# Dense queries and keys, one softmax batch for both head groups and sums in four tiles in the front of a vision-transformer kernel

### Which function is being tuned?

```python
h = patches @ W + b; h = concat(cls, h) + pos
q, k, v = split(layernorm(h) @ w_qkv.T)       # 12 heads, d = 16, padded to 64 rows
attn2 = softmax(q * d**-0.5 @ k.T)            # all 32 images (attn1 and attn3 are the same here)
# pseudo-inverse: its scale needs a maximum over ALL images
z = swapaxes(attn2) / (max(col_sums(attn2)) * max(row_sums(attn2)))
for _ in range(6):
    xz = attn2 @ z
    z = 0.25 * z @ (13 I - xz @ (15 I - xz @ (7 I - xz)))
out = attn2 @ (z @ (attn2 @ v)) @ w_proj.T + b_proj
h = h + out; h = h + ffn_block(layernorm(h))
```

### What does the change do?

- Queries and keys are no longer laid out with gaps. The first 128 features (heads 0 to 7) are one full product, the last 64 (heads 8 to 11) are a product of 64 columns, the queries' to rows 0 to 63 and the keys' to rows 64 to 127. The copies out of the accumulator select heads with 0/1 masks: eight query copies a chunk and two of the last four heads' keys on ScalarE, and one product of VectorE (128 x 3 units x tokens) for the first eight heads' keys.
- One softmax batch holds both head groups: 9 batches instead of 18, of 12 or 16 units (three or four images), the large ones over two banks.
- The column sums go to four tiles of 32 rows instead of two of 64. The last batch's product is split between GpSimd and VectorE.
- The banks are assigned anew, transposes go to a free part of the embedding's banks, the clears of banks C0 and C1 are removed and one of another bank (C2) is added, the third own image's U is made ahead of the spread of the maxima, and the four orders are rewritten.
- The host lays the weights and masks out accordingly (384 instead of 512 weight columns).

```diff
-BATCHES = [(0, OWN, g, 0) for g in range(NG)]
+LOW, HIGH = HALF_ROWS
+
+
+WIDE_HEADS = 128 // DH
+LATE_ROWS = D - 128
+UNIT_SLOTS = NG * HU
+
+
+FIRST_IMAGES = 3
+BATCHES = [(0, OWN, 0)]
 for chunk in range(1, len(CHUNKS)):
     first = CHUNKS[chunk][0]
-    for i, n in ((0, OWN), (OWN, CHUNK_IMAGES - OWN)):
-        BATCHES += [(first + i, n, g, chunk) for g in range(NG)]
+    BATCHES += [(first, FIRST_IMAGES, chunk), (first + FIRST_IMAGES, CHUNK_IMAGES - FIRST_IMAGES, chunk)]
+
+
+def one_bank(b):
+    return BATCHES[b][1] < OWN
 
 
 def last_batch(chunk):
-    return max(b for b, batch in enumerate(BATCHES) if batch[3] == chunk)
-
-
-BATCH_UNITS = [n * HALVES for _, n, _, _ in BATCHES]
-UNIT0 = [sum(BATCH_UNITS[:b]) for b in range(len(BATCHES))]
+    return max(b for b, batch in enumerate(BATCHES) if batch[2] == chunk)
+
+
+BATCH_UNITS = [n * NU for _, n, _ in BATCHES]
+UNIT0 = [first * NU for first, _, _ in BATCHES]
 OWN_UNITS = OWN * NU
-
-PAIRS = len(BATCHES) // NG
-SUM_ROWS = 64 + HU * PAIRS
-SUM_COLS = max(BATCH_UNITS) * S
+LAST = len(BATCHES) - 1
+SPLIT = BATCH_UNITS[LAST] // 2
...
+SUM_TILES = 4
+SUM_COLS = max(BATCH_UNITS) // SUM_TILES * S
+
+
+KEY_COPIES = 3
+QUERY_COPIES = UNIT_SLOTS + WIDE_HEADS - NG * HU
...
-        qm = sb("qm", [128, NG, IMAGES, HU, S], scoring)
-        kt = sb("kt", [128, NG, KEY_IMAGES, HALVES, S], scoring)
+        qm = sb("qm", [128, IMAGES, UNIT_SLOTS, S], scoring)
+        kt = sb("kt", [128, KEY_IMAGES, NU, S], scoring)
...
-        emb_bank, qk_bank, tr_bank, sc_bank, cs_bank = bank[0:2], bank[2:4], bank[4], bank[5:7], bank[7]
-
-        u_bank = [sc_bank[0], sc_bank[1], qk_bank[1], cs_bank]
-
-        inv_bank = [bank[0], bank[1], bank[4], qk_bank[0]]
-        spread_max = bank[4][:, 256:512]
+        emb_bank, query_bank, key_bank, cs_bank = bank[0:2], bank[2], bank[3], bank[7]
+
+        first_turn = [bank[4], bank[5]]
+        small_bank, large_banks = bank[4], ps[:, 5:7, :]
+        v_bank = bank[2:4]
+        u_bank = [bank[5], bank[6], bank[4], bank[7]]
+
+        inv_bank = bank[0:4]
+        fill_bank = bank[2]
+        spread_max = bank[3][:, 256:512]
...
-        PE_ORDER = ("E0 E1 E2 T0 W2 T1 E3 Q0 T2 E4 T3 S0 Q1 E5 S1 T4 E6 S2 T5 M0 Q2 M1 E7 S3 T6 E8 S4 T7 M2 "
-                    "Q3 M3 E9 S5 T8 S6 T9 M4 Q4 C0 C1 A0 M5 S7 A1 S8 G0 G1 C3 V0 V1 M6 M7 G2 G3 M8 U0 U1").split()
-
-        DVE_ORDER = ("F0 B0 F1 B1 F2 F3 B2 B3 F4 S0 S1 B4 N0 N1 F5 S2 S3 B5 N2 N3 F6 S4 S5 B6 N4 N5 F7 S6 S7 B7 N6 N7 F8 S8 S9 "
-                     "B8 N8 N9 F9 S10 S11 B9 N10 S12 S13 N11 A0 N12 N13 S14 S15 N14 S16 S17 N15 N16 N17").split()
-
-        ACT_ORDER = ("T0 T1 Q0 T2 T3 X0 X1 Q1 T4 X2 X3 T5 X4 X5 Q2 T6 X6 X7 T7 X8 X9 Q3 T8 X10 X11 T9 X12 X13 Q4 A0 X14 "
-                     "X15 A1 X16 X17 G0 G1 V0 V1 G2 G3 U0 U1").split()
-
-        POOL_ORDER = "R2 R3 R4 C0 N0 N1 R5 N2 N3 R6 N4 N5 R7 N6 N7 R8 N8 N9 R9 N10 N11 N12 N13 N14 N15 N16 N17".split()
+        PE_ORDER = ("E0 E1 E2 T0 W2 T1 E3 T2 Q0 E4 T3 S0 Q1 E5 T4 S1 S2 T5 M0 Q2 E6 E7 T6 S3 S4 T7 M1 M2 "
+                    "Q3 E8 E9 T8 S5 S6 T9 M3 M4 Q4 A0 A1 M5 M6 S7 S8 C2 C3 G0 G1 V0 V1 M7 G2 G3 M8 U0 U1 U2").split()
+
+        DVE_ORDER = ("F0 B0 F1 B1 F2 B2 F3 K0 B3 F4 S0 B4 K1 F5 N0 B5 S1 S2 K2 N1 F6 N2 B6 F7 B7 S3 S4 K3 N3 A0 "
+                     "F8 N4 B8 F9 B9 S5 S6 N5 K4 N6 S7 S8 N7 N8").split()
+
+        ACT_ORDER = ("T0 T1 T2 Q0 K0 T3 Q1 K1 X0 T4 T5 X1 X2 Q2 K2 T6 T7 X3 X4 Q3 K3 T8 X5 T9 X6 Q4 K4 A0 A1 "
+                     "X7 X8 G0 G1 V0 V1 G2 G3 U0 U1").split()
+
+        POOL_ORDER = "R2 R3 C0 R4 R5 N0 N1 R6 N2 R7 N3 R8 N4 R9 N5 N6 N7 N8".split()
...
             def qk(chunk):
-                first, n, t0, nt_ = CHUNKS[chunk]
-                cs = slice(cols(t0).start, cols(t0 + nt_ - 1).stop)
+                cs = chunk_cols(chunk)
                 width = cs.stop - cs.start
                 if chunk == 0:
                     pe.wait_ge(qk1_in, QK1_IN)
                     pe.wait_ge(btok_sb, 1)
 
-                pe.wait_ge(xt_sb, t0 + nt_)
+                pe.wait_ge(xt_sb, sum(CHUNKS[chunk][2:]))
+
+                def wide_heads(dst, c0):
+
+                    for k in range(2):
+                        last = mm(dst[:, 0:width], wqk1t[k][:, c0:c0 + 128], xt[:, k, cs], start=(k == 0), stop=(k == 1))
+                    return last
+
+                if chunk >= 1:
+
+                    pe.wait_ge(q_sb, QUERY_COPIES * chunk)
+                wide_heads(query_bank, 0)
+                if chunk >= 1:
+
+                    pe.wait_ge(k_sb, KEY_COPIES * chunk)
+                for k in range(2):
+                    for kind, (dst, rows) in enumerate(((query_bank, LOW), (key_bank, HIGH))):
+                        last = mm(dst[rows, width:2 * width], wqk1t[k][:, kind * D + 128:(kind + 1) * D], xt[:, k, cs],
+                                  start=(k == 0), stop=(k == 1))
+                        if k == 1 and kind == 0:
+                            last.then_inc(qk_ps, 1)
+                wide_heads(key_bank, D).then_inc(qk_ps, 1)
+
+            def scores(b):
+
+                first, n, chunk = BATCHES[b]
+
+                pe.wait_ge(q_sb, QUERY_COPIES * (chunk + 1))
+                pe.wait_ge(k_sb, KEY_COPIES * (chunk + 1))
+                if b == 1:
+                    pe.wait_ge(cls_done, 2)
+                if b >= 2:
+
+                    pe.wait_ge(sub_done, b - 1)
                 for g in range(NG):
-                    if chunk >= 1:
-
-                        pe.wait_ge(qk_sb, (chunk - 1) * QK_PIECES + (g + 1) * GROUP_PIECES)
-                    for kind in range(2):
-                        dst = qk_bank[g][:, kind * width:(kind + 1) * width]
-                        mm(dst, wqk[0][0][:, 2 * g + kind, :], xt[:, 0, cs], start=True, stop=False)
-                        last = mm(dst, wqk[0][1][:, 2 * g + kind, :], xt[:, 1, cs], start=False, stop=True)
-                    last.then_inc(qk_ps, 1)
-
-            def scores(pair):
-
-
-                for g in range(NG):
-                    b = 2 * pair + g
-                    img, n, _, chunk = BATCHES[b]
-
-                    pe.wait_ge(qk_sb, QK_PIECES * chunk + GROUP_PIECES * (g + 1))
-                    if b == 2:
-                        pe.wait_ge(cls_done, 2 * NG)
-                    if b >= 2:
-
-                        pe.wait_ge(sub_done, b - 1)
                     for i in range(n):
-                        c = i * HALVES * S
-                        last = mm(sc_bank[g][0:R, c:c + HALVES * S], qm[:, g, img + i, :, :].rearrange("p h n -> p (h n)"),
-                                  kt[:, g, key_image(img + i), :, :].rearrange("p k n -> p (k n)"), start=True, stop=True)
-                    last.then_inc(sc_ps, 1)
-
-            def sums(pair):
-
-                if pair == 0:
+                        dst, place = (small_bank, g * n + i) if one_bank(b) else (bank[5 + g], i)
+                        c = place * HALVES * S
+                        last = mm(dst[0:R, c:c + HALVES * S], qm[:, first + i, g * HU:(g + 1) * HU, :].rearrange("p h n -> p (h n)"),
+                                  kt[:, key_image(first + i), g * HALVES:(g + 1) * HALVES, :].rearrange("p u n -> p (u n)"),
+                                  start=True, stop=True)
+                last.then_inc(sc_ps, 1)
+
+            def sums(b):
+
+                if b == 0:
                     pe.wait_ge(late_in, 16)
-                pe.wait_ge(en_done, NG * (pair + 1))
-                for g, rows in enumerate(HALF_ROWS):
-                    b = NG * pair + g
-                    n = BATCH_UNITS[b]
-                    mm(cs_bank[rows, 0:n * S], sel[pair], ex[:, UNIT0[b]:UNIT0[b] + n, :].rearrange("p u n -> p (u n)"),
-                       start=(pair == 0), stop=(pair == PAIRS - 1)).then_inc(cs_ps, 1)
+                if b == LAST:
+                    pe.wait_ge(en_last, 2)
+                else:
+                    pe.wait_ge(en_done, b + 1)
+                n = BATCH_UNITS[b] // SUM_TILES
+                for j in range(SUM_TILES):
+                    u0 = UNIT0[b] + j * n
+                    last = mm(cs_bank[j * 32:(j + 1) * 32, 0:n * S], sel[b], ex[:, u0:u0 + n, :].rearrange("p u n -> p (u n)"),
+                              start=(b == 0), stop=(b == LAST))
+                last.then_inc(cs_ps, 1)
 
             def clear_inverse(s):
 
-                if s == 0:
-                    pe.wait_ge(h_done, TILES)
+                if s == 2:
+                    pe.wait_ge(q_sb, QUERY_COPIES * len(CHUNKS))
                 if s == 3:
-                    pe.wait_ge(qk_sb, QK_PIECES * len(CHUNKS))
+                    pe.wait_ge(k_sb, KEY_COPIES * len(CHUNKS))
                 clear(inv_bank[s])
...
             def own_u(s):
-                if s < 2:
-
-                    pe.wait_ge(sub_done, len(BATCHES) - 1 + s)
+                if s < 3:
+
+                    pe.wait_ge(sub_done, LAST + ((s == 2) == one_bank(LAST)))
...
```

(189 more changed lines are left out.)

51 lines of the change are left out of this document (26 added, 25 removed).

### What did one profiled run look like?

The page is one execution under the profiler, slowest core; times in us unless marked ns, Lnnn a source line. Parts: engine busy times, 40 slices in busy tenths (PEclk is TensorE's granted clock), DMA queues, the critical chain, the costliest instruction groups (busy, mean ns, idle before and its releaser), DMA issues.

```text
span 171.0 us, 6327 instructions; the slowest of 8 cores (170.2 to 171.0 us)
## 1 busy us (share of the span) xinstructions
PE 162.3 (95%) x2708; PEld 144.9 (85%) x2708; DVE 93.8 (55%) x323; ACT 69.8 (41%) x192; POOL 51.2 (30%) x104
## 2 busy tenths in 40 slices
PE   7996999999999999999999998999989999999982
PEld 5786989977988788779999987978879999999982
DVE  1026355892992986977566637783576344433311
ACT  3001458437256485452433342046446144443320
POOL 8254333152341331435566626400520000000000
PEclk9999999999999999999999999999999999999999
DMA  6899863599950000000000009995000000000000
GB/s 104 240 276 314 288 150 97 140 288 306 315 236 0 4 0 0 4 4 6 0 0 0 0 9 287 308 313 198 0 0 6 0 4 2 4 0 4 0 4 27
DMA packets 7232, 16.83 MB, mean 98 GB/s; under 512 B 1362, under 2 KB 3243, under 8 KB 7212
## 3 DMA queue, kind: packets, MB, share of 16 engines
q1 hardware_dynamic: 7094, 16.49, 32.3%
q10 hardware_dynamic: 118, 0.06, 0.1%
HBM read 16.43 MB, written 0.11 MB: 97 GB/s over the span
## 4 chain that ended last, share of the span: by engine, by line
PE 70%; DVE 13%; DMA 4%; POOL 4%; issue 3%; ACT 3%; SPq 1%; DVEq 0%; ACTq 0%; POOLq 0%
PE ps L677 14%; PE ps L844 11%; PE ps L828 10%; PE ps L535 7%; PE ps L584 6%; PE ps L565 5%; PE ps L566 4%; DMA own_pos_sb<-pos_own 4%; PE ps L596 3%; PE ps L502 2%; DVE ex_sb L1054 1%; PE ps L695 1%; PE ps L749 1%; ACT qm_sb L872 1%; DVE mx_sb L1052 1%
## 5 line engine op out<-in xcount | busy, mean ns | idle before, releaser
L996 ACT ACTIVATE ht_sb<-ps,b1t_sb 128x148 f32<-128x148 f32 x48 | 15.8, 381 | 22.8 <-PE ps L828 19.8
L1253 DVE TENSOR_TENSOR ht_sb<-ht_sb,cb_sb 128x148 f32<-128x148 f32 x48 | 13.3, 310 | 19.8 <-ACT ht_sb L996 19.5
L828 PE MATMUL ps<-xm_sb,w1t_sb 64*128 64x148 f32 x288 | 21.1, 293 | 0.1
L828 PEld LDWEIGHTS ps<-xm_sb,w1t_sb 64*128 64x128 f32 x288 | 18.9, 187 | 1.6 <-issue 1.2
L844 PE MATMUL ps<-ht_sb,w2t_sb 128*64 128x148 f32 x288 | 19.9, 291 | 0.0
L844 PEld LDWEIGHTS ps<-ht_sb,w2t_sb 128*64 128x64 f32 x288 | 17.9, 137 | 0.9 <-issue 0.9
L1284 POOL TENSOR_TENSOR ex_sb<-ex_sb,rz_sb 114x304 f32<-114x304 f32 (+1 forms) x18 | 11.6, 645 | 22.0 <-DVE rz_sb L1065 22.0
L1325 POOL TENSOR_TENSOR v_sb<-x_sb,cst_sb 128x228 f32<-128x228 f32 x24 | 14.4, 634 | 11.0 <-PE ps L677 11.0
L535 PE MATMUL ps<-first_in_sb,pt_oth_sb 128*126 128x192 f32 x96 | 17.2, 328 | 0.0
L535 PEld LDWEIGHTS ps<-first_in_sb,pt_oth_sb 128*126 128x126 f32 x96 | 15.5, 188 | 1.0 <-issue 0.9
L584 PEld LDWEIGHTS ps<-kt_sb,qm_sb 128*114 128x114 f32 x128 | 14.0, 180 | 1.5 <-issue 1.0
(11 more groups left out here) (173 smaller groups left out, 261.0 us busy)
## 6 DMA issues: line engine op xcount, KB each, us to landing
w1t_sb<-w SPq DMA_DIRECT2D x8, 576.0 KB, 11.2
w2t_sb<-w SPq DMA_DIRECT2D x8, 576.0 KB, 6.9
pt_oth_sb<-pat_oth SPq DMA_DIRECT2D x8, 378.0 KB, 8.9
wqk_sb<-wqk SPq DMA_DIRECT2D x3, 192.0 KB, 7.7
pickt_sb<-pick SPq DMA_DIRECT2D x1, 512.0 KB
first_in_sb<-first SPq DMA_DIRECT2D x1, 402.0 KB, 5.8
wv_sb<-wv SPq DMA_DIRECT2D x4, 72.0 KB
wproj_sb<-wproj SPq DMA_DIRECT2D x1, 288.0 KB
```

Of the source, the lines that this page charges most:

```text
L828: last = mm(h_bank[hidden_bank(j + i)][:, 0:MC], w1t[rows, e, f // 2, c, :], xm[rows, c, :], start=(c == 0), stop=(c == KC - 1))
L996: nc.scalar.activation(ht[:, j % RING, :], h_bank[hidden_bank(j)][:, 0:MC], ACT.Gelu, bias=b1t[:, e, f:f + 1])\
L1253: VE.tensor_tensor(ht[:, j % RING, :], ht[:, j % RING, :], cb[:, j // FC, :], ALU.mult).then_inc(hc_done, 1)
```

### How fast was the old version?

| | |
|---|---|
| time, median of 3 | 175.27 us (173.26 to 175.28) |
| span of the profiled execution, slowest core | 171.0 us |
| spans of the eight cores | 170.2 to 171.0 us, granted clock 0.994 to 1.000 |
| TensorE busy in the span | 162.3 us (95%) |
| VectorE, ScalarE, GpSimd busy | 93.8, 69.8, 51.2 us |
| first product of the pseudo-inverse | 76.77 us after the span's start |
| TensorE, VectorE, ScalarE, GpSimd busy from 25 to 50 us | 25.0, 18.5, 13.1, 8.7 us |

### Did it help?

Run time went up by 8.9%.

The changed kernel takes 190.78 us (median of 4, 188.63 to 191.34), the kernel before 174.7 us (median of 4). The ratio is 1.089, 95% interval 1.077 to 1.101 (both from the fast executions of each kernel alone): slower by 9%, where 173.3 us were forecast. No cause in the prediction is of that size.

A forecast was written before the change was run, and what follows sets the result against it. TensorE was taken to bound the changed stage: 2.9 us from query and key products, less 0.6 and 0.4 given back at its end, about 1.9 us gained, so 173.3 us, range 170.0 to 176.3.

The forecast's parts named there:

- stay about as they are: Around the ninth tile's transpose, 54.55 to 56.56 us: TensorE's 2.0 us of waiting for VectorE was to remain about unchanged.
- strongest way to the other side: Last three chunks: coarser batches leave TensorE waiting about 1.5 us more in each, giving 178 us; chance of slower 0.10.
- Products of queries and keys: Query and key instructions per chunk: 16 cost like 13, 0.63 us less for four chunks, 0.4 for the first, 2.9 us.
- Sums in four tiles: Column sums: half the columns but twice the instructions, pairwise bound again, so no gain was counted.
- late query copies: End of the stage: the last scores need eight query copies of about 0.4 us instead of five at a time.
- the column sums of the seventh batch: Before the last scores: sums wait for the last key product, a norm and a GpSimd product growing from 0.64 to 1.15 us.
- 1.4 us of gains to be eaten there: End of the stage: delays eat the last chunk's 0.63 us and the 0.77 us of two removed clears.
- The relief for VectorE: VectorE: nine fewer batches save 6 us of fixed cost; the new masked key product takes back 4.3 us.

### Why was the prediction wrong?

**Main cause: TensorE's clock.** The changed kernel lets TensorE stand still for 2.23 us before the ninth tile's transpose and for 2.47 us (1.53 us where the clock had already fallen) before the column sums of the seventh of nine softmax batches. Behind the first, four of eight cores dropped from the full 2.4 GHz to 1.2 GHz (granted clock 1.00 to 0.50), behind the second two more, and at 88 to 97 us all six were back at full clock. The metric is the slowest core, so the span of 189.0 us counts and not the 174.2 to 174.5 us of the two cores that kept their clock: 14.5 us of the loss are the clock. (The slowest span grew by 18.0 us, of which 3.5 are the longer waits at full clock; the times, which contain a few us beside the span, differ by 16.1.) Both standstills have a part in the 14.5 us: the two cores that fell behind the second alone have spans of 181.0 us, 6.5 us over a core at full clock, and a core that fell behind the first was back at full clock at 70.6 us, stood still again for 1.53 us and was at half clock once more from 74 to 94 us. Products of zeros in the two standstills, all else unchanged, brought 190.8 us down to 179.4 us; a standstill of 2.3 us put into the kernel before, all else unchanged, halved its clock for a time on six of eight cores and made 173.2 us into 180.8 us. The Trainium skill's page "TensorE: Matmul & The Clock Gate" (Part 1, "What's actually happening") says that a gate between the clock's source and the array lets through a share of the pulses by how busy the array has recently been; the halving behind a standstill agrees with that.

**The step that failed: a wait read off the chain.** The prediction said that before the change TensorE had already waited 2.0 us for VectorE in the stretch around the ninth tile's transpose (54.55 to 56.56 us), and that these would "stay about as they are". Those were rows of VectorE in the chain of waits, not idle time of TensorE. Its own timeline in the kernel before has it busy for nearly all of it:

```profile
54.38 1.73 PE L584 MATMUL ps<-kt_sb,qm_sb 128*114 128x76 f32 x16
55.94 0.38 PE L502 MATMUL ps<-cst_sb,xn_sb 126*96 126x126 f32 x2
56.56 1.68 PE L584 MATMUL ps<-kt_sb,qm_sb 128*114 128x76 f32 x12 [0.24 <-DVE ex_sb L1054]
```

The only wait there was 0.24 us, behind the transpose; before the transpose there was none. After the change there were 2.23 us: a wait that had been priced as unchanged was new. In the trace of the changed kernel it is made by the order of VectorE: the own images' scaled copy, 1.8 us, and two softmax norms stand around the normalisation that TensorE needs next, at a point where TensorE's new order has two embeddings one after the other and then this transpose. With that one copy moved to where VectorE was idle, the wait was 0.49 us and the time 182.9 us.

**The clock was not in the prediction at all.** Its strongest way to the other side was that coarser batches make TensorE wait 1.5 us more in each of the last three chunks, 178 us, as if a wait cost its own length. Longer waits did come, two of them of 2.2 and 2.5 us, but the slowest core paid 14.5 us for them beyond their own length.

**Products of queries and keys: right mechanism, somewhat over-sized.** Half of these products are now half as wide, on alternating halves of the array. The forecast was the time of 13 instructions for the former 16, 0.63 us less for each of the four chunks of seven images, 0.4 for the first chunk, 2.9 us in all. The eight half-wide instructions took 1.00 us where eight wide ones take some 1.8, and a chunk of seven images went from between 3.45 and 3.60 us to between 2.95 and 3.01 us: 0.5 to 0.6 us less. The first chunk gained 0.17 us (2.07 to 1.90), all five some 2.3 us. The Trainium skill's page "TensorE: Matmul & The Clock Gate" (Part 3, "Packing small matmuls — row/col tiling") says that products on different tiles of the array run at the same time; the trace agrees, and shows it for pairs.

**Sums in four tiles: mis-sized at zero.** The column sums were given no gain, because their instructions have half the columns but are twice as many. For the own images eight instructions of 152 columns took 0.39 us (34.91 to 35.30) where four of 304 had taken 0.66 (35.34 to 36.00); for the first chunk of seven images sixteen took 0.59 us where eight had taken 1.20. Up to the last chunk's queries this saved about 1.4 us. With the queries and keys TensorE's work there shrank by 3.1 us.

**Where that gain went.** Between 14 us and the last chunk's queries TensorE's waits grew by 4.7 us, so these queries began at 60.50 us instead of 58.92, on a core at full clock. From there to the first product of the pseudo-inverse it took 19.2 us instead of 17.9. For that second part the prediction had named late query copies and the column sums of the seventh batch (it calls it the sixth, counting from 0) as what holds up the last scores, and was right in kind: the sums did, behind a key product of 0.95 us, a norm and a GpSimd product of 1.2 us. It expected 1.4 us of gains to be eaten there; it was a standstill of 2.47 us. Moving these sums behind the last scores did not help: with the scaled copy moved too, TensorE still waited 1.64 us, now for ScalarE's query and key copies, and the time was 182.3 us, against 182.9 us with the copy moved alone. The relief for VectorE, forecast at 1.7 us net, bought no time: its busy time fell from 93.8 to 92.8 us, and TensorE's waits for VectorE from 14 to 76 us grew from 1.5 to 4.3 us.

**With the long falls of the clock gone** the change is still not a gain. With the scaled copy moved and the second standstill filled with products of zeros the kernel took 176.8 us, ratio 1.0185 (1.0145 to 1.0225); the core that kept its clock had 173.2 us, against 170.9 before. Of those 2.3 us 1.3 had been lost before the first product of the pseudo-inverse (78.11 us instead of 76.77), in the shorter waits that are left there; which part of the change makes how much of them was not separated. Most of the rest is a pause of TensorE of 0.8 us inside the pseudo-inverse whose cause is not shown.

**What stays open.** Why a fall behind the first standstill ended after 10 to 14 us in the kernel before and on one core of the changed one, but lasted 38 to 41 us on three others, though TensorE's row shows 5.00 of 5.00 us busy from 65 to 70 us in both kernels; the second standstill lies on the way, but no run removed it alone. Why falls behind the second one lasted 20 us and more on most cores. And what makes the clock fall for some microseconds near 76 us once the long standstills are gone.

### What carries over to other kernels?

Price a wait of TensorE twice: by its length, and by what follows if the granted clock halves behind it. Here two standstills of 2.2 and 2.5 us, as they are at full clock, cost the slowest of eight cores 14.5 us by the clock alone, and the second by itself 6.5 us, and with eight cores it is enough that one of them falls. Before an order of instructions is rewritten, list for each wait of TensorE in its own timeline, not in the chain of waits, which queue stands before the tile that it needs, and put long work that nobody needs soon (here a copy of 1.8 us) where that queue is idle; where TensorE was busy for 25.0 of 25 us before a change, as here, no wait is free.

### What did the runs show of the hardware?

- In the profiled executions the clock fell behind a standstill of 1.3 us on one core of eight, of 1.6 us on four, of 2.0 us on all eight, of 2.2 us on four, of 2.3 us on six, and of 2.5 us on two of the four cores that were still at full clock; the 1.3 and 2.3 us were put into the same place of the kernel before, the others lie in variants of the changed kernel. Cores 2 and 4 of the changed kernel, whose traces agree to 0.1 us up to there (the transpose began at 56.09 and 56.08 us), parted: nothing in these rows tells which core will fall, and the slowest decides.
- At half clock TensorE's own share looks better, not worse: 5.00 of 5.00 us busy. Only the instruction count of a stretch and the granted clock show it.
- With 42 filler instructions that ran inside TensorE's waits the first product of the pseudo-inverse began no later (79.33 and 79.62 us on two cores, 79.71 without), yet TensorE paused 0.6 to 1.4 us a few microseconds behind it, for a cause that is not shown, and the spans of cores with a clock of 0.995 or more grew from 174.2 and 174.5 to between 175.1 and 176.0 us.
- Four tiles of 32 columns ran in 0.39 us what two of 64 had run in 0.66 us, though float products come as two instructions on the same tile.
